# Cross-attention matmul and quantised feed-forward on one core: one ctx part in four on ScalarE and GpSimd, transposes copied by VectorE, a new order of jobs in stage one, and a buffer of its own for tile 1 of stage two

## The chip, the cores and the metric

The kernel runs on one core of one Trainium2 chip. The metric is the device time of one execution in microseconds (us); smaller is better. The kernel before takes 1088.82 us, the median of three runs (1086.21 to 1089.29).

## The reference

```
x:   2 x 1024 x 2048 f32          ctx: 2 x 2048 x 2048 f32
q1 = clip(round(layernorm(x)/s1 + z1), 0, 255);  q2 = clip(round(ctx/s2 + z2), 0, 255)
x  = x + ((q1 - z1)*s1) @ ((q2 - z2)*s2)                      per batch
h  = bf16(layernorm(x))
qg, sg = rowwise int8 of h*inv_gate;  qu, su = rowwise int8 of h*inv_up
gate = (qg @ w_gate.T)*sg*s_wgate;    up = (qu @ w_up.T)*su*s_wup       (1024 columns each)
inter = bf16(clip(silu(gate)*up, -10, 10));  qi, si = rowwise int8 of inter*inv_inter
out = x + (qi @ w_down.T)*si*s_wdown                           (2048 columns)
```

All scales and zero points of the first product are data (`params`); the weights are f32 that hold integers times a spread.

## The kernel before

The kernel is written for each engine apart, with semaphores set by hand. Every engine runs its own list of instructions in order; what stands in the list is set by tables that a step number indexes.

**Stage one, the first product.** The rows of x are 16 tiles of 128 rows (0 to 7 are batch 0, 8 to 15 batch 1). ctx of a batch is cut into 4 chunks of 512 columns, and each chunk into 4 parts of 1 MB (128x2048 f32 in `ctx_stage`): 32 parts in all, 16 for each batch. One *group* is the product of one tile and one chunk: 16 matmuls of 128x512 that add up in one PSUM bank (L1024). There are 64 groups, 32 in each batch, and the *step* `g` of most tables is the number of a group.

A part goes this way: ScalarE's queue loads it (`load_quad`, L414) into one of three stages; VectorE quantises it to 8 bits in one of two `ctx_u8` buffers (`quant_quad`, L715); ScalarE takes 128 off and casts it to f16 into the chunk's slot (`cast_quad`, L423). VectorE adds the four parts of a chunk into `ctx_colacc` (`col_add`, the first pair at L727, the others at L730), TensorE sums that over its partitions with a matrix of ones (L995), ScalarE makes of it the bias of the chunk (`col_bias`, L452), which corrects the product for the zero point, and GpSimd adds it to each group's result (`adjust`, L670) after VectorE has scaled the result and added x (`evacuate`, L756). `quad_at` says at which step a part is quantised and cast, `add_at` when it is added, `colsum_after` behind which group its sum stands, `colbias_at` when the bias is made.

An x tile goes this way: loaded by SP; statistics on VectorE (`row_stats`, L737 and L740); scale and bias of the row on GpSimd (L631 to L635); ScalarE writes it as 8-bit numbers (L431) and casts them to f16 (L439). Tiles 0 to 3 are transposed by TensorE (L1006) into two PSUM banks, and ScalarE copies each half out (`turn_out`, L445). The other tiles are transposed by DMAs that SP issues (L246). `stats_at` and `quantise_at` set the steps.

When all four chunks of a tile are adjusted, SP stores it as x2 to the scratch in HBM (`store_x2`), from where stage two reads it again.

**Stage two, gate and up.** The weights are loaded as f32, scaled (their greatest absolute value is found on ScalarE, L469), and split into a high and a low f16 half (ScalarE L483, VectorE L797). They come in four parts of 512 columns: 0 and 1 first, 2 and 3 later. For each of the 16 tiles there are four *jobs* of 32 matmuls (L1044), one for each part. A tile's data come so: x2 into `bufA` (`load_x2`), statistics (L737), scalars on GpSimd (L642 to L645), layernorm to bf16 on ScalarE (`h_bf16`, L493), times the gate's smoothing on GpSimd *into `bufA`* (L651), greatest absolute value and 8-bit rounding on VectorE (L818, L809), cast to f16 on ScalarE (`cast_q`, L505), and a DMA transpose by SP; then the same for up (L663, L818, L809, L505). One `bufA` serves all tiles, so that tile 1's load waits until tile 0's up values have been rounded.

**Stage three, down,** is of no part in the change; its jobs are interleaved with those of stage two.

Four places set the order around the change: the tables above; the lists of SP (after x tile 7 its transposes and x2 stores alternate); ScalarE's list, in whose opening `cast_quad`, `quantise_x` and `turn_out` alternate; and the list of VectorE behind step 63, which orders the head of stage two by hand.

## Time and profile before

| what | value |
|---|---|
| median of three runs | 1088.82 us |
| the profiled execution's own time | 1088.12 us |
| its span in the trace | 1086.4 us |
| granted TensorE clock, mean over the span | 0.947 of full |
| busy: TensorE, VectorE, ScalarE, GpSimd | 936.9, 675.3, 367.2, 276.8 us |
| from the first step of stage one to its end and the jobs of weights 0 and 1 to those of all four | 28.13 to 477.58 us |
| from there to the end | 608.82 us |

All times in the rows below are microseconds from the span's start, unless marked ns; 1.72 us of the profiled execution lie outside its span. PE is TensorE, DVE VectorE, ACT ScalarE, POOL GpSimd, SP the engine that only issues DMAs. L12 is line 12 of the kernel before. A row of the timeline has the start, the duration, the engine, line and operation, what it writes and reads, and in square brackets the time that the engine was idle ahead of it and what ended that. The names of a family of buffers stand without their numbers (`ctx_slot` for `ctx_slot0` to `ctx_slot3`).

### The profile page before, as it was taken

The numbers are of one execution on the slowest core, as the hardware profiler recorded it, in microseconds if no ns is written. First come the engines' busy times: TensorE is split into PE (matmuls) and PEld (weight loads), VectorE is DVE, ScalarE is ACT, GpSimd is POOL, SyncE is SP. The second block draws the span as 40 slices with busy tenths as digits, with TensorE's granted clock in tenths as the row PEclk, the third lists the DMA queues.
The fourth block names the chain that finished last, engine by engine and source line by source line (L and its number), as shares of the span: only waits on it lengthen the run. The fifth ranks groups of instructions, "written<-read, shape, count | busy, mean of one in ns | idle before, by whom it ended". The sixth has DMA issues, their size and how long they took to land.

```text
span 1086.4 us, 11255 instructions
## 1 busy us (share of the span) xinstructions
PE 936.9 (86%) x4192; PEld 415.2 (38%) x4192; DVE 675.3 (62%) x1006; ACT 367.2 (34%) x289; POOL 276.8 (25%) x247
## 2 busy tenths in 40 slices
PE   0578787899797377799999999999959989999998
PEld 0233333344342132234444444444424434444443
DVE  4447548667395467777777777777564696444444
ACT  3834537547431574222222222222225620000000
POOL 2123643444353302033333333333330000000000
PEclk9989899899898698799999999999979999999999
DMA  8449598985846820333333333333339641795112
GB/s 347 156 152 349 158 352 250 321 354 168 297 155 197 323 79 1 97 87 87 87 86 81 86 88 87 85 83 84 82 85 334 216 147 40 261 341 172 77 74 82
DMA packets 131654, 179.51 MB, mean 165 GB/s; under 512 B 111120, under 2 KB 111120, under 8 KB 113808
## 3 DMA queue, kind: packets, MB, share of 16 engines
q1 hardware_dynamic: 126992, 145.25, 42.2%
q10 hardware_dynamic: 4608, 33.56, 8.2%
q8 instruction: 33, 0.54, 0.2%
q14 instruction: 21, 0.17, 0.0%
HBM read 113.77 MB, written 37.75 MB: 139 GB/s over the span
## 4 chain that ended last, share of the span: by engine, by line
PE 55%; DVE 13%; DMA 10%; ACT 9%; issue 9%; POOL 2%; ACTq 1%; SPq 0%; DVEq 0%; POOLq 0%
PE ps L1044 35%; PE ps L1056 18%; DMA q1T<-x_q 5%; DVE w_slots L797 4%; ACT ctx_slot L423 2%; PE ps L1024 2%; ACT x_i L431 2%; DVE ctx_u L715 2%; ACT x_q L439 1%; DVE small_operands L737 1%; DMA x_tile<-in_x 1%; DMA w_raw<-in_w_gu 1%; DMA w_raw<-in_w_dn 1%; DMA ctx_stage<-in_ctx 1%; ACT w_slots L483 1%
## 5 line engine op out<-in xcount | busy, mean ns | idle before, releaser
L1024 PE MATMUL ps<-ctx_slot,q1T 128*128 128x512 f16 x1024 | 238.3, 396 | 34.4 <-ACT q1T L445 13.4
L1044 PE MATMUL ps<-w_slots,qT_odd 128*128 128x512 f16 x1024 | 231.6, 389 | 35.7 <-issue 35.6
L1044 PE MATMUL ps<-w_slots,qT_even 128*128 128x512 f16 x1024 | 232.3, 390 | 27.0 <-DVE w_slots L797 10.2
L1056 PE MATMUL ps<-w_slots,qiT 128*128 128x512 f16 x1024 | 223.2, 381 | 5.1 <-DVE gate_and_up L839 4.8
L1024 PEld LDWEIGHTS ps<-ctx_slot,q1T 128*128 128x128 f16 x1024 | 102.8, 101 | 166.9 <-issue 17.9
L1044 PEld LDWEIGHTS ps<-w_slots,qT_odd 128*128 128x128 f16 x1024 | 101.6, 100 | 164.9 <-issue 51.4
L1044 PEld LDWEIGHTS ps<-w_slots,qT_even 128*128 128x128 f16 x1024 | 101.7, 100 | 156.9 <-issue 32.7
L1056 PEld LDWEIGHTS ps<-w_slots,qiT 128*128 128x128 f16 x1024 | 100.4, 98 | 127.7 <-DVE w_slots L797 5.3
L670 POOL TENSOR_TENSOR x_tile<-x_tile,col_bias 128x512 f32<-128x512 f32 x64 | 93.8, 1477 | 150.2 <-DVE x_tile L756 87.6
L505 ACT ACTIVATE q_f<-q_i 128x2048 f16<-128x2048 int8 x32 | 61.1, 1910 | 197.6 <-DVE q_i L809 197.6
L818 DVE TENSOR_REDUCE small_operands<-x_and_xs 128x1 f32<-128x2048 f32 x19 | 43.4, 2284 | 112.9 <-POOL x_and_xs L651 108.9
L868 DVE SCALAR_TENSOR_TENSOR down_tmp<-ps,small_operands,down_scales_b 128x512 f32<-128x512 f32 x64 | 48.0, 750 | 98.6 <-PE ps L1056 98.6
L423 ACT ACTIVATE ctx_slot<-ctx_u 128x2048 f16<-128x2048 uint8 x32 | 60.9, 1907 | 93.2 <-DVE ctx_u L715 92.9
L756 DVE SCALAR_TENSOR_TENSOR x_tile<-ps,small_operands,x_tile 128x512 f32<-128x512 f32 x64 | 46.8, 738 | 58.2 <-PE ps L1024 58.0
L797 DVE SCALAR_TENSOR_TENSOR w_slots<-w_raw,small_operands,w_slots 128x1024 f16<-128x1024 f32 x48 | 69.5, 1448 | 16.2 <-ACT w_slots L483 12.7
L651 POOL TENSOR_TENSOR x_and_xs<-h_bf,inv_gate_b 128x2048 f32<-128x2048 bf16 x16 | 65.5, 4092 | 33.2 <-ACT h_bf L493 33.2
L642 POOL TENSOR_SCALAR small_operands<-small_operands 128x1 f32<-128x1 f32 x16 | 3.0, 191 | 278.0 <-DVE small_operands L740 278.0
L483 ACT ACTIVATE w_slots<-w_raw,small_operands 128x1024 f16<-128x1024 f32 x48 | 52.4, 1139 | 29.9 <-DVE small_operands L780 16.7
L493 ACT ACTIVATE h_bf<-x_and_xs,small_operands 128x2048 bf16<-128x2048 f32 x16 | 33.5, 2094 | 73.3 <-POOL small_operands L645 73.3
L663 POOL TENSOR_TENSOR xs_up<-h_bf,inv_up_b 128x2048 f32<-128x2048 bf16 x13 | 53.2, 4095 | 0.0
L737 DVE BATCH_NORM_STATS2 small_operands<-x_and_xs 128x6 f32<-128x512 f32 x64 | 39.5, 681 | 17.4 <-DMA x_and_xs<-x_scratch 17.0
L715 DVE TENSOR_SCALAR ctx_u<-ctx_stage,small_operands 128x2048 uint8<-128x2048 f32 x32 | 47.8, 1496 | 3.6 <-ACT ctx_slot L423 3.5
(86 smaller groups left out, 654.0 us busy)
## 6 DMA issues: line engine op xcount, KB each, us to landing
ctx_stage<-in_ctx ACTq DMA_DIRECT2D x32, 1024.0 KB, 7.4
x_tile<-in_x SPq DMA_DIRECT2D x16, 1024.0 KB, 8.5
x_scratch<-x_tile SPq DMA_DIRECT2D x16, 1024.0 KB, 5.8
w_raw<-in_w_gu SPq DMA_DIRECT2D x16, 1024.0 KB, 10.4
x_and_xs<-x_scratch SPq DMA_DIRECT2D x16, 1024.0 KB, 5.7
x_tile<-x_scratch SPq DMA_DIRECT2D x16, 1024.0 KB, 9.0
out_x<-x_tile SPq DMA_DIRECT2D x15, 1024.0 KB, 5.1
w_raw<-in_w_dn SPq DMA_DIRECT2D x8, 1024.0 KB, 9.1
```

What stands on the lines that cost most here:

```text
L423: nc.scalar.activation(ctx_s[j % 4][:, 4 * kq:4 * kq + 4, :], cu8[:, q % 2, :, :], ACT.Copy, bias=-CENTRE).then_inc(c_cast, 1)
L483: nc.scalar.activation(hi[:, a * 2 * CW:(a + 1) * 2 * CW], raw[:, raw_unit(p, g), a * 2 * CW:(a + 1) * 2 * CW], ACT.Identity, bias=0.0, sc ...
L505: nc.scalar.activation(q16[:, :], q8[:, :], ACT.Copy).then_inc(q16_ready[which], 1)
L651: nc.gpsimd.tensor_tensor(bufA[:, :], hb[:, :], invg_b[:, :], ALU.mult).then_inc(xs_ready[0], 1)
L663: nc.gpsimd.tensor_tensor(dst[:, :], hb[:, :], invu_b[:, :], ALU.mult).then_inc(xs_ready[1], 1)
L670: nc.gpsimd.tensor_tensor(part, part, colb[:, j % 4, :], ALU.add).then_inc(adj_done, 1)
L715: nc.vector.tensor_scalar(cu8[:, q % 2, :, :], stage[q % 3][:, :, :], is2[:, 0:1], qp[:, 3:4], ALU.mult, ALU.add).then_inc(c_quant, 1)
L737: ins = nc.vector.bn_stats(stats[:, 6 * c:6 * c + 6], src[:, c * CW:(c + 1) * CW])
L797: nc.vector.scalar_tensor_tensor(lo[:, cols], raw[:, raw_unit(p, g), cols], wsc[:, p:p + 1], hi[:, cols], ALU.mult, ALU.subtract).then_inc ...
L1024: last = nc.tensor.matmul(ps[:, bank(g), :], q1T[m][:, k, :], ctx_s[j % 4][:, k, :], start=(k == 0), stop=(k == KT - 1))
L1044: last = nc.tensor.matmul(ps[:, bank(S2 + i), :], qT[t % 2][:, which, k, :], wsl[:, unit(p, k // 4), hl, k % 4, :], start=(k == 0 and hl = ...
L1056: last = nc.tensor.matmul(ps[:, bank(S3 + i), :], qiT[t % 8][:, k, :], wsl[:, unit(4 + c, k // 4), hl, k % 4, :], start=(k == 0 and hl == ...
```

## The change

1. **One part in four goes another way.** Of each chunk the fourth part (part number 3 modulo 4) is quantised by ScalarE instead of VectorE, and cast to f16 by GpSimd instead of ScalarE (`cast_last_quad`). Two new semaphores, `c3_quant` and `c3_cast`, go with it; `plain(q)` counts the parts of the old way. The load of a part waits for the one three before it, whichever engine quantised that.
2. **The copies of the transposes of tiles 0 to 3** (`turn_out`) are VectorE's.
3. **Other orders in stage one.** The column additions of batch 0 come up to four groups later, and with them `colsum_after` and `colbias_at`; GpSimd's `adjust` runs up to two groups at a step once their bias is there (`adjust_at`). In ScalarE's opening all four first x tiles stand among parts 0 to 4. The parameters are loaded on GpSimd's queue instead of SP's; x tile 0 is loaded as two halves, one on SP's queue and one on ScalarE's, each first there. On SP three transposes (tiles 4 to 6) stand ahead of the first x2 store.
4. **Stage two.** Tile 1's x2 has a buffer `x2_second` of its own, so its load, statistics and scalars move into steps 61 and 62. VectorE's list behind step 63 puts tile 1's up values ahead of the scale of weights part 2, and the statistics of tile 2 ahead of the splits of part 3.

```
+        x2_b = at("x2_second", c1 + 8, [P, D], fp32)
...
-        add_at = {g + 1: q for g, q in quad_at.items()}
...
-        colsum_after = {2: 0, 5: 1, 9: 2, 13: 3, 25: 4, 29: 5, 33: 6, 37: 7}
+        adds_at = {4: (1,), 5: (2,), 6: (3,), 7: (5,), 8: (6,), 9: (7,), 10: (9, 10), 11: (11,), 12: (13,), 13: (14,), 14: (15,)}
+        adds_at.update({g + 1: (q,) for g, q in quad_at.items() if g >= 20})
...
+        colsum_after = {6: 0, 9: 1, 11: 2, 14: 3, 25: 4, 29: 5, 33: 6, 37: 7}
...
+        def plain(q):
+            return q + 1 - (q + 1) // 4
...
+                elif m == 13:
+                    sp.wait_ge(c3_cast, QUADS // 4)
...
+                if m == 0:
+                    sp.dma_start(X[0][:, 0:D // 2], x_f[0:P, 0:D // 2]).then_inc(x_loaded[0], 16)
+                    return
...
                 elif t == 1:
-                    sp.wait_ge(pe_done, chunk_end[5])
+                    sp.wait_ge(hb_ready, 2)
...
-            for m in range(4):
-                transpose_x(4 + m)
+            for m in range(4, 7):
+                transpose_x(m)
+            store_x2(0)
+            transpose_x(7)
+            for m in range(1, 4):
                 store_x2(m)
...
             def cast_quad(q):
...
+                if kq == 3:
+                    act.wait_ge(c_loaded[q % 3], 16 * (q // 3 + 1))
+                    act.wait_ge(c_cast, plain(q - 2))
+                    nc.scalar.activation(cu8[:, q % 2, :, :], stage[q % 3][:, :, :], ACT.Identity, bias=qp[:, 3:4],
+                                         scale=is2[:, 0:1]).then_inc(c3_quant, 1)
+                    return
...
+            act.dma_start(X[0][:, D // 2:D], x_f[0:P, D // 2:D]).then_inc(x_loaded[0], 16)
             for q in range(3):
                 load_quad(q)
             act.wait_ge(scalars_ready, 1)
+            quantise_x(0)
             cast_quad(0)
-            quantise_x(0)
             cast_quad(1)
-            turn_out(0)
+            quantise_x(1)
             cast_quad(2)
             cast_quad(3)
-            quantise_x(1)
-            turn_out(1)
+            quantise_x(2)
+            cast_quad(4)
+            quantise_x(3)
...
+            def cast_last_quad(j):
+                q = 4 * j + 3
+                pool.wait_ge(c3_quant, j + 1)
+                if j >= 4:
+                    pool.wait_ge(pe_done, chunk_end[j - 4])
+                nc.gpsimd.tensor_scalar(ctx_s[j % 4][:, 12:16, :], cu8[:, q % 2, :, :], -CENTRE, 1.0, ALU.add,
+                                        ALU.mult).then_inc(c3_cast, 1)
...
+            def turn_out(m):
+                for half in range(2):
+                    n = 2 * turned.index(m) + half
+                    dve.wait_ge(pe_turned, n + 1)
+                    nc.vector.tensor_copy(q1T[m][:, 8 * half:8 * half + 8, :].rearrange("p a b -> p (a b)"),
+                                          ps[:, 5 + half, :].bitcast(fp16)).then_inc(turned_out, 1)
...
             sw_scale(1)
-            ln2_stats(1)
             quantise(0, 1)
+            evac_gate(0, 0)
+            quantise(1, 1)
             w_scale(2)
             sw_scale(2)
-            quantise(1, 1)
-            evac_gate(0, 0)
+            evac_up(0, 0)
...
+            ln2_stats(2)
             for g in range(4):
                 w_lo(3, g)
-            ln2_stats(2)
```

**The first place in the order of instructions:** VectorE in the first groups. `x_tile_58` to `x_tile_61` are tiles 0 to 3, and L756 with one of them is the evacuation of the group of this tile; `ctx_stage_55` to `57` are the stages of the parts, `ctx_slot_51` and `52` the slots of chunks 0 and 1. The kernel before:

```order
L737 BN_STATS small_operands<-x_tile_61 128x6 x4
L740 BN_AGGR small_operands<-small_operands 128x2
L730 TENSOR_TENSOR ctx_colacc<-ctx_colacc,ctx_slot_51 128x2048
L756 SCALAR_TENSOR_TENSOR x_tile_58<-ps,small_operands,x_tile_58 128x512
L715 TENSOR_SCALAR ctx_u_92<-ctx_stage_57,small_operands 128x2048
L730 TENSOR_TENSOR ctx_colacc<-ctx_colacc,ctx_slot_51 128x2048
L756 SCALAR_TENSOR_TENSOR x_tile_59<-ps,small_operands,x_tile_59 128x512
L727 TENSOR_TENSOR ctx_colacc<-ctx_slot_52 128x2048
L715 TENSOR_SCALAR ctx_u_92<-ctx_stage_55,small_operands 128x2048
L756 SCALAR_TENSOR_TENSOR x_tile_60<-ps,small_operands,x_tile_60 128x512
L730 TENSOR_TENSOR ctx_colacc<-ctx_colacc,ctx_slot_52 128x2048
L715 TENSOR_SCALAR ctx_u_92<-ctx_stage_56,small_operands 128x2048
```

And the changed kernel, whose lines are other ones (L762 quantises a part, L769 copies a half of a transpose, L779 is the first addition of a chunk, L808 evacuates):

```order
L789 BN_STATS small_operands<-x_tile_61 128x6 x4
L792 BN_AGGR small_operands<-small_operands 128x2
L762 TENSOR_SCALAR ctx_u_92<-ctx_stage_56,small_operands 128x2048
L808 SCALAR_TENSOR_TENSOR x_tile_58<-ps,small_operands,x_tile_58 128x512
L762 TENSOR_SCALAR ctx_u_92<-ctx_stage_57,small_operands 128x2048
L808 SCALAR_TENSOR_TENSOR x_tile_59<-ps,small_operands,x_tile_59 128x512
L762 TENSOR_SCALAR ctx_u_92<-ctx_stage_55,small_operands 128x2048
L769 COPY q1T_76<-ps 128x1024 x2
L808 SCALAR_TENSOR_TENSOR x_tile_60<-ps,small_operands,x_tile_60 128x512
L769 COPY q1T_77<-ps 128x1024 x2
L808 SCALAR_TENSOR_TENSOR x_tile_61<-ps,small_operands,x_tile_61 128x512
L779 TENSOR_TENSOR ctx_colacc<-ctx_slot_51 128x2048
```

The column additions of chunk 0 are gone from between the first evacuations and begin behind group 3; the first addition of chunk 1 (L727), which stood between groups 1 and 2, comes later still. The copies of tiles 2 and 3 stand in VectorE's list, those of tile 2 behind the quantisation of part 6 (`ctx_stage_55`).

**The second place:** ScalarE at chunk 5, in the second batch. L431 and L439 are the 8-bit and the f16 pass of an x tile, L414 the load of a part, L423 the cast of one, L452 the bias. The kernel before:

```order
L414 DMA ctx_stage2_57<-in_ctx 128x2048
L423 ACTIVATE ctx_slot1_52<-ctx_u8_92 128x2048
L431 ACTIVATE x_i8_91<-x_tile9_67,small_operands_134 128x2048
L439 ACTIVATE x_q16_90,small_operands_134<-x_i8_91 128x2048
L414 DMA ctx_stage0_55<-in_ctx 128x2048
L423 ACTIVATE ctx_slot1_52<-ctx_u8_92 128x2048
L414 DMA ctx_stage1_56<-in_ctx 128x2048
L423 ACTIVATE ctx_slot1_52<-ctx_u8_92 128x2048
L452 ACTIVATE col_bias_94<-ps,small_operands_134 128x512
L431 ACTIVATE x_i8_91<-x_tile10_68,small_operands_134 128x2048
L439 ACTIVATE x_q16_90,small_operands_134<-x_i8_91 128x2048
L423 ACTIVATE ctx_slot1_52<-ctx_u8_92 128x2048
```

The changed kernel (L462 and L470 the x tile, L439 the load, L455 the cast, L476 the bias, L446 the new quantisation of a fourth part):

```order
L455 ACTIVATE ctx_slot1_52<-ctx_u8_92 128x2048
L462 ACTIVATE x_i8_91<-x_tile9_67,small_operands_135 128x2048
L470 ACTIVATE x_q16_90,small_operands_135<-x_i8_91 128x2048
L439 DMA ctx_stage0_55<-in_ctx 128x2048
L455 ACTIVATE ctx_slot1_52<-ctx_u8_92 128x2048
L439 DMA ctx_stage1_56<-in_ctx 128x2048
L455 ACTIVATE ctx_slot1_52<-ctx_u8_92 128x2048
L476 ACTIVATE col_bias_94<-ps,small_operands_135 128x512
L462 ACTIVATE x_i8_91<-x_tile10_68,small_operands_135 128x2048
L470 ACTIVATE x_q16_90,small_operands_135<-x_i8_91 128x2048
L446 ACTIVATE ctx_u8_92<-ctx_stage2_57,small_operands_135 128x2048
```

In the place of the chunk's fourth cast, behind x tile 10, stands the quantisation of the fourth part; the cast that completes the chunk is no longer in this list, it is GpSimd's. The number of passes of 2048 columns on ScalarE is the same.

**The third place:** SP at the head of stage two. `q_f16` is the rounded tile; it is transposed once for gate and once for up, into `qT_even` for tile 0 and `qT_odd` for tile 1. The kernel before:

```order
L274 DMA_TRANSPOSE qT_even_98<-q_f16_101 128x16x128
L254 DMA w_raw_49<-in_w_gu 128x2048 x2
L274 DMA_TRANSPOSE qT_even_98<-q_f16_101 128x16x128
L264 DMA x2_and_xs_95<-x2_scratch 128x2048
L250 DMA x2_scratch<-x_tile13_71 128x2048
L250 DMA x2_scratch<-x_tile14_72 128x2048
L254 DMA w_raw_49<-in_w_gu 128x2048 x2
L250 DMA x2_scratch<-x_tile15_73 128x2048
```

The changed kernel:

```order
L284 DMA x2_second_98<-x2_scratch 128x2048
L295 DMA_TRANSPOSE qT_even_99<-q_f16_102 128x16x128
L274 DMA w_raw_49<-in_w_gu 128x2048 x2
L270 DMA x2_scratch<-x_tile13_71 128x2048
L270 DMA x2_scratch<-x_tile14_72 128x2048
L295 DMA_TRANSPOSE qT_even_99<-q_f16_102 128x16x128
L274 DMA w_raw_49<-in_w_gu 128x2048 x2
L270 DMA x2_scratch<-x_tile15_73 128x2048
```

Tile 1's x2 is loaded ahead of tile 0's first transpose, into the new buffer, where it stood behind the second; two x2 stores now stand ahead of the second transpose.

## Rows read from the trace of the kernel before

**Rows 1.** Busy time by stage: stretch, length, PE, PEld, DVE, ACT, POOL, clock, DMA, GB/s.

```profile
28.13:131.63 103.50, 76.67 (x336) 34.01 (x336) 61.54 (x70) 56.26 (x40) 33.98 (x44) 0.90 0.56 202
131.63:149.75 18.12, 13.27 (x53) 5.37 (x54) 2.92 (x4) 6.10 (x5) 5.30 (x6) 0.91 0.89 278
...
329.07:477.58 148.51, 97.80 (x385) 40.34 (x385) 91.74 (x144) 58.28 (x50) 37.27 (x23) 0.83 0.42 132
477.58:1086.40 608.82, 587.66 (x2688) 263.34 (x2688) 381.25 (x592) 136.15 (x109) 111.18 (x72) 0.98 0.42 126
```

**Rows 2.** Timeline of TensorE in stage one; x48 is three groups, x256 sixteen.

```profile
66.86 12.45 PE L1024 MATMUL ps<-ctx_slot,q1T 128*128 128x512 f16 x48 [6.85 <-ACT q1T L445]
...
229.94 55.42 PE L1024 MATMUL ps<-ctx_slot,q1T 128*128 128x512 f16 x256
```

**Rows 3.** Timeline of VectorE and ScalarE in the opening.

```profile
13.64 2.47 DVE L737 BATCH_NORM_STATS2 small_operands<-x_tile 128x6 f32<-128x512 f32 x4 [5.55 <-DMA x_tile<-in_x]
...
20.33 2.09 ACT L431 ACTIVATE x_i<-x_tile,small_operands 128x2048 int8<-128x2048 f32 x1 [0.32 <-POOL small_operands L635]
...
50.29 1.92 ACT L445 ACTIVATE q1T<-ps 128x1024 f16<-128x1024 f16 x2
...
60.12 1.23 DVE L727 TENSOR_TENSOR ctx_colacc<-ctx_slot 128x2048 f16<-128x2048 f16 x1 [11.91 <-PE ps L995]
```

**Rows 4.** Timeline of TensorE in the second batch: the column sums.

```profile
192.09 1.89 PE L995 MATMUL ps<-ctx_colacc,ones 128*128 128x512 f16 x4 [7.35 <-DVE ctx_colacc L730]
...
212.60 1.04 PE L995 MATMUL ps<-ctx_colacc,ones 128*128 128x512 f16 x4 [3.21 <-DVE ctx_colacc L730]
```

**Rows 5.** Timeline of ScalarE, GpSimd and VectorE at the head of stage two.

```profile
340.09 1.91 ACT L505 ACTIVATE q_f<-q_i 128x2048 f16<-128x2048 int8 x1 [8.40 <-DVE q_i L809]
...
355.74 2.09 ACT L493 ACTIVATE h_bf<-x_and_xs,small_operands 128x2048 bf16<-128x2048 f32 x1 [13.74 <-POOL small_operands L645]
...
366.17 4.09 POOL L663 TENSOR_TENSOR x_and_xs<-h_bf,inv_up_b 128x2048 f32<-128x2048 bf16 x1 [4.17 <-DVE q_i L809]
...
374.06 2.28 DVE L818 TENSOR_REDUCE small_operands<-x_and_xs 128x1 f32<-128x2048 f32 x1
```

**Rows 6.** Timeline of TensorE there: first jobs of tile 1, part 3, tile 2.

```profile
372.44 9.79 PE L1044 MATMUL ps<-w_slots,qT_odd 128*128 128x512 f16 x32 [18.98 <-issue]
384.44 8.75 PE L1044 MATMUL ps<-w_slots,qT_odd 128*128 128x512 f16 x32 [2.21 <-issue]
...
417.40 9.51 PE L1044 MATMUL ps<-w_slots,qT_even 128*128 128x512 f16 x32 [6.94 <-DVE w_slots L797]
...
438.18 9.35 PE L1044 MATMUL ps<-w_slots,qT_even 128*128 128x512 f16 x32 [4.36 <-issue]
```

**Rows 7.** Views of two lines of VectorE (ns, least, median, most) and of `ctx_stage`.

```profile
L730 DVE TENSOR_TENSOR ctx_colacc<-ctx_colacc,ctx_slot x16: 1162/1226/2280, 35.3 to 227.8; 128x2048 f16<-128x2048 f16 x16
...
L715 DVE TENSOR_SCALAR ctx_u<-ctx_stage,small_operands x32: 1276/1342/2292, 16.3 to 224.5; 128x2048 uint8<-128x2048 f32 x32
...
DMA to landing us min/median/max: 4.7/7.4/17.1
```

**Rows 8.** Lines apart by shape, 0 to 330 us: count, busy us, mean ns, idle.

```profile
L431 ACT ACTIVATE x_i<-x_tile,small_operands 128x2048 int8<-128x2048 f32 x16 | 33.4, 2085 | 13.9 <-POOL small_operands L635 13.6
L439 ACT ACTIVATE x_q<-x_i 128x2048 f16<-128x2048 int8 x16 | 30.6, 1910 | 8.9 <-DMA q1T<-x_q 8.5
...
L445 ACT ACTIVATE q1T<-ps 128x1024 f16<-128x1024 f16 x8 | 7.7, 1011 | 1.1 <-PE ps L1006 1.1
```

**Rows 9.** The costliest groups of the page, the whole span: columns as in rows 8.

```profile
L423 ACT ACTIVATE ctx_slot<-ctx_u 128x2048 f16<-128x2048 uint8 x32 | 60.9, 1907 | 93.2 <-DVE ctx_u L715 92.9
...
L651 POOL TENSOR_TENSOR x_and_xs<-h_bf,inv_gate_b 128x2048 f32<-128x2048 bf16 x16 | 65.5, 4092 | 33.2 <-ACT h_bf L493 33.2
```

**Rows 10.** Timeline of VectorE in the second batch: its first pass and last addition.

```profile
149.75 1.34 DVE L715 TENSOR_SCALAR ctx_u<-ctx_stage,small_operands 128x2048 uint8<-128x2048 f32 x1
...
227.78 1.23 DVE L730 TENSOR_TENSOR ctx_colacc<-ctx_colacc,ctx_slot 128x2048 f16<-128x2048 f16 x1 [1.31 <-ACT ctx_slot L423]
```

More of the change, by code:

```diff
@@ L417, in cast_quad @@
                 j, kq = q // 4, q % 4
-                act.wait_ge(c_quant, q + 1)
-                if q + 3 < QUADS:
-                    load_quad(q + 3)
+                if kq == 3:
[4 more added lines that the diff above has]
+                    return
+                act.wait_ge(c_quant, plain(q))
+                for ahead in ((q + 2, q + 3) if kq == 0 and q else (q + 3,)):
+                    if ahead < QUADS and (kq < 2 or ahead % 4 != 2):
+                        load_quad(ahead)
                 if j >= 4:
```

135 lines of the change are left out of this document (75 added, 60 removed).

## The prediction

> **What bounds the kernel now.** I read first the busy time by stage, then TensorE's timeline with the work that ended each of its waits, then the timelines of the engines named there. After 477.58 us TensorE is busy 587.66 of 608.82 us [rows 1]; nothing that the change touches runs there, so what comes off before that point comes off the end. Ahead of it, TensorE is busy 76.67 of 103.50 us in the first sixteen groups and 97.80 of 148.51 us at the head of stage two, at a mean granted clock of 0.90 and 0.83. A group without a wait costs 55.42/16 = 3.46 us [rows 2].
>
> In the first sixteen groups the bound is a loop between VectorE and ScalarE. ScalarE casts the parts, quantises four x tiles and copies their transposes; it ends the copies of the third tile at 50.29 + 1.92 = 52.21 us [rows 3]. The copies of the fourth stand behind the cast of part 5, which waits for VectorE, which stood 11.91 us in a column addition until the first column sum had left `acc` [rows 3]. So group 3 starts at 66.86 us, after 6.85 us without work [rows 2]. In the second batch the column sums are late: TensorE waits 7.35 and 3.21 us for `ctx_colacc` [rows 4]. At the head of stage two, tile 1's x2 cannot be loaded until tile 0 has left `bufA`: tile 0's last cast ends at 340.09 + 1.91 = 342.00 us, tile 1's bf16 pass starts at 355.74 [rows 5], and its first job comes 18.98 us after TensorE fell idle [rows 6].
>
> **The change part by part.** All on the profiled execution's clock (1088.12 us; the median of three runs is 0.70 above it).
>
> *Opening.* VectorE's constants are done 5.55 us before tile 0 lands at 13.64 [rows 3], so at 8.09. Tile 0 now comes as two half loads, each first on its queue. A full part takes 4.7 us at least and 7.4 in the median [rows 7]; the halves land between 4.7 and, as before, 13.64. I take 8.5, the median and a microsecond for the issue, since half of the bytes stand ahead. The parameters move to GpSimd's queue; I cost that at nothing, because VectorE had 5.55 us to spare; if they come with the old tile load, the gain of 5.1 us is gone. From 8.5 the first x pass starts 20.33 − 13.64 = 6.7 us later, at 15.2 instead of 20.33 [rows 3].
>
> From there ScalarE has four x tiles at 2.085 + 1.910 = 4.0 us [rows 8], four casts at 1.907 [rows 9], and one quantisation of a part, priced as the same-shaped x pass, 2.1: 25.7 us in all, so 40.9 at the earliest. The copies are VectorE's now; from PSUM, 1024 columns, ScalarE took 1.011 [rows 8]; I take 1.0, between 0.7 and 2.3 (the slow VectorE pass of 2048 [rows 7]). In VectorE's new list the quantisation of part 6 stands ahead of the copies of tile 2 (the first place in the order of instructions). Part 6 is loaded when ScalarE reaches part 4, after three x tiles, three casts and its quantisation: 15.2 + 12.0 + 5.7 + 2.1 = 35.0, with hand-overs 35.4; it lands 7.4 later, at 42.8; quantised at 44.2, copies at 46.2, group 2 with tile 3's transposes inside (partly at the low clock) to 52.2, evacuation and copies of tile 3 to 55. **Group 3 starts at 55 instead of 66.86: −11.9.**
>
> *Groups 3 to 15.* Thirteen groups take 45.0, four column sums at 1.04 [rows 4] 4.2, a first half group at the low clock 1.7 more; I add 2.3 for small waits for GpSimd's last parts and 2 for VectorE passes that meet GpSimd: 110 instead of 131.63. **−21.6 so far.** The column additions moved up to four groups later are hidden by VectorE's waits for TensorE; what is late next is the bias, hence GpSimd's adjusts, hence the x2 stores, which SP now issues behind three transposes instead of between them. Groups 16 to 19 then take 4 × 3.46 plus 2 of waits for transposes, 15.9 instead of 18.12 [rows 1]. Group 20's first VectorE pass is at 126.6 instead of 149.75 [rows 10]: **−23.1.**
>
> *The second batch.* From that pass to the last column addition it takes 227.78 + 1.23 − 149.75 = 79.3 us [rows 10], for sixteen parts. ScalarE is nearly always at work here. Of every chunk, the fourth part now goes ScalarE (2.1), GpSimd, VectorE's addition, where the cast of 1.907 alone stood between ScalarE's list and the addition. The GpSimd cast is not in the trace. Bounds: 4.092 us, its two-input pass over 2048 columns, and half of it, 2.05, for one input [rows 9]. I take 3.0, the middle, since the type conversion from 8 bits is unknown. So 2.1 + 3.0 − 1.9 = 3.2 more for chunks 4 and 5, where an x tile fills ScalarE (the second place there), and about 1.0 for chunks 6 and 7, where VectorE's pass of 1.3 and its hand-over fall away: **+8.4**, paid by TensorE in longer waits for the column sums. Between 0 and +13.
>
> The Trainium skill, GPSIMD Engine Reference, Engine selection, sends elementwise work to VectorE, with one-input work on GpSimd roughly at line rate; by that the cast would be an estimated 2.3 us, and the sum 2.8 lower. No row of this trace has such an operation.
>
> Behind it SP loads x tile 13 only when GpSimd's last cast is done, and the first weights stand behind that load on SP: **+2**, between 0 and +3, at the tile 15 end of the stage.
>
> *Stage two.* Tile 1 has its own buffer; its load and statistics lie in steps 58 to 61, where VectorE waits for GpSimd anyway. Its bf16 pass can follow tile 0's last cast: 342.00 instead of 355.74, −13.7, and the same chain behind it brings the first job to 358.7 instead of 372.44 [rows 6]. The second job gains more: its data were done at 366.17 + 4.09 = 370.26, VectorE took them at 374.06 because the scale of weights part 2 stood ahead [rows 5]; that is now behind: 17.5, 366.9 instead of 384.44. Weights part 2 follows with it. Part 3 is put off by the statistics of tile 2, which stood behind it (a pass of 2.47 [rows 3], 2.7 with its sum): its first job at 417.40 − 17.5 + 2.7 = 402.6; two jobs of 9.5 [rows 6] and, at the full clock, 2 × 3.46 = 6.9 bring tile 2 to 419 instead of 438.18 [rows 6]: **−19**, between −13.7 and −21. The transposes of tile 0's up values now stand on SP behind two x2 stores; I cost that at nothing, since TensorE waits there until 358.7; with that cover gone it would be a microsecond.
>
> Sum: −23.1 + 8.4 + 2 − 19 = −31.7, so 1056.4 on the profiled clock and 1057 on the median's.
>
> **The rivals.**
>
> *GpSimd's cast is quick* (2.05 us, one operand): four chunks are 0.95 better each, 1053. For it: one input. Against: 8-bit source. The Trainium skill's rule above is this case. 15%.
>
> *GpSimd and VectorE get in each other's way.* VectorE's column addition takes 1.226 us in the median and 2.280 at worst, the part's quantisation 1.342 and 2.292 [rows 7]: the long ones lie beside GpSimd's adjusts. If two passes per chunk are hit beside each cast, 8 × 2 × 1.0 = 16, less the 2 allowed: 1071. The Trainium skill, GPSIMD Engine Reference, Specifications, says that GpSimd shares its SBUF interfaces with VectorE's two-input passes; by that rule, the trace agrees with 2.280 against 1.226. Against: VectorE mostly waits in these stretches. 17%.
>
> *The opening is not earlier*: parameters or halves land with the old 13.64: 1062. 10%.
>
> *Stage two gains only the load*, 13.7: 1062. For it: weights part 2 may be bound by its own passes. 12%.
>
> *Slower: the cast itself becomes the bound.* Each microsecond over 3.0 lies on the column sum, and on TensorE's last quarter of a group, once per chunk; eight chunks eat 31.7 when the cast takes 7.0 us. At 8.2, twice the two-input pass [rows 9], it is 8 × 5.2 = 41.6, so 1098. For it: no row shows GpSimd converting 8-bit data. Against: its 2048-column passes keep to 4.09. 6%.
>
> **How the numbers follow.** The forecast has 40%, the rivals 15, 17, 10, 12 and 6. The low end is a quick cast (−4), −21 in stage two (−2), nothing lost to meetings and weights (−4), and not all at once: 1045. The high end takes in the meetings with a cast of 4.1 (4 × 1.1): 1076. Outside lie the slow cast and some 12% on the edges. A measurement here can tell 0.3% (3.3 us) from no change; all but the last case are far beyond it: faster 0.93, same 0.02, slower 0.05.
>
> **What would show it.** In the new profile: group 3 at 55 and group 16 at 110; GpSimd's 128x2048 cast of uint8 at 3.0; waits for column sums in batch two longer than 7.35 and 3.21; tile 1's first stage-two job 14 us earlier against tile 0's. I am wrong where the cast is over 5 us, where part 6 is not what tile 2's copies wait for, or where the time after 477 us is not shifted whole.

## The result and the profile after

The changed kernel takes **1055.32 us** (median of four runs, 1053.20 to 1058.52) against 1088.73; the ratio is 0.970, interval 0.9671 to 0.9729. The forecast was 1057 in a range of 1045 to 1076. The profiled execution is the longest of the four (1058.52 us, span 1056.8), so the two traces differ by 29.6 us and the medians by 33.4; the readings below go by the traces.

The busy time by stage, columns as in [rows 1], the stretches cut at the same events: the start of group 0, the end of group 16, VectorE's first pass of the second batch, the last column sum, the end of stage one, TensorE's steady part, the end.

```profile
22.73:112.00 89.27, 74.93 (x337) 33.34 (x338) 60.43 (x74) 54.00 (x38) 37.03 (x46) 0.90 0.62 229
112.00:126.52 14.52, 11.45 (x54) 4.82 (x52) 2.92 (x4) 3.98 (x3) 9.18 (x8) 1.00 0.91 292
126.52:217.74 91.22, 71.57 (x302) 30.57 (x301) 55.55 (x63) 48.20 (x31) 45.52 (x41) 0.89 0.90 307
...
317.83:446.82 128.99, 98.50 (x384) 40.70 (x385) 89.47 (x143) 58.17 (x50) 38.37 (x23) 0.85 0.48 144
446.82:1056.80 609.98, 589.26 (x2688) 263.91 (x2688) 381.26 (x592) 136.16 (x109) 111.22 (x72) 0.98 0.41 126
```

Up to the second batch 23.2 us are gained (126.52 against 149.75 in [rows 10]). The second batch gives 11 back: 91.22 us to the end of its last column sum, where it was 80.19 (149.75 to 229.94, where the long row of [rows 2] starts). The head of stage two is shorter by 19.5, and the steady part, 609.98 against 608.82 [rows 1], comes earlier whole but for 1.2. The second batch in the trace before, by its busy times, and the two of its column sums that [rows 4] do not show:

```profile
149.75:229.94 80.19, 67.88 (x301) 29.61 (x300) 59.52 (x67) 47.80 (x31) 36.16 (x38) 0.94 0.90 318
```

```profile
169.90 1.04 PE L995 MATMUL ps<-ctx_colacc,ones 128*128 128x512 f16 x4
...
229.07 1.04 PE L995 MATMUL ps<-ctx_colacc,ones 128*128 128x512 f16 x4 [1.62 <-DVE ctx_colacc L730]
```

TensorE's timeline of the changed kernel: the first row is group 0's last quarter with half of group 1, the second begins with group 3, the next four are the column sums of the second batch, and then stage two's first jobs (tile 0 gate and up, tile 1 gate and up, part 3, tile 2).

```profile
33.38 5.30 PE L1079 MATMUL ps<-ctx_slot,q1T 128*128 128x512 f16 x12 [2.08 <-POOL ctx_slot L698]
...
53.20 13.99 PE L1079 MATMUL ps<-ctx_slot,q1T 128*128 128x512 f16 x64 [2.04 <-DVE q1T L769]
...
151.28 1.89 PE L1048 MATMUL ps<-ctx_colacc,ones 128*128 128x512 f16 x4 [4.74 <-DVE ctx_colacc L782]
...
176.24 1.89 PE L1048 MATMUL ps<-ctx_colacc,ones 128*128 128x512 f16 x4 [8.09 <-DVE ctx_colacc L782]
...
197.88 1.89 PE L1048 MATMUL ps<-ctx_colacc,ones 128*128 128x512 f16 x4 [5.29 <-DVE ctx_colacc L782]
...
216.86 1.04 PE L1048 MATMUL ps<-ctx_colacc,ones 128*128 128x512 f16 x4 [1.52 <-DVE ctx_colacc L782]
...
323.99 9.77 PE L1099 MATMUL ps<-w_slots,qT_even 128*128 128x512 f16 x32 [6.17 <-DMA qT_even<-q_f]
337.80 9.69 PE L1099 MATMUL ps<-w_slots,qT_even 128*128 128x512 f16 x32 [4.04 <-issue]
351.58 9.63 PE L1099 MATMUL ps<-w_slots,qT_odd 128*128 128x512 f16 x32 [4.09 <-issue]
363.29 8.75 PE L1099 MATMUL ps<-w_slots,qT_odd 128*128 128x512 f16 x32 [2.08 <-DVE w_slots L849]
...
392.14 9.84 PE L1099 MATMUL ps<-w_slots,qT_even 128*128 128x512 f16 x32 [6.28 <-DVE w_slots L849]
...
408.72 7.07 PE L1099 MATMUL ps<-w_slots,qT_even 128*128 128x512 f16 x32
```

Group 3 starts at 53.20 instead of 66.86 [rows 2]. The column sums that waited 7.35 and 3.21 us [rows 4] now wait 8.09 and 5.29; three of the four sums take 1.89 us where the fourth takes 1.04, in a stretch whose granted clock is 0.89 (0.94 in the trace before). Tile 1's first job comes 20.9 us earlier than in [rows 6], tile 2's first 29.5.

The lines apart by shape, 0 to 330 us, columns as in [rows 8]: the new passes.

```profile
L446 ACT ACTIVATE ctx_u<-ctx_stage,small_operands 128x2048 uint8<-128x2048 f32 x8 | 16.6, 2080 | 0.0
L698 POOL TENSOR_SCALAR ctx_slot<-ctx_u 128x2048 f16<-128x2048 uint8 x8 | 15.9, 1991 | 72.9 <-ACT ctx_u L446 72.9
...
L769 DVE COPY q1T<-ps 128x1024 f16<-128x1024 f16 x8 | 5.2, 685 | 4.0 <-PE ps L1059 4.0
```

ScalarE's quantisation costs what an x pass costs. GpSimd's cast takes 1.99 us in the mean and 1.90 in seven of eight, and GpSimd waited 72.9 us for ScalarE ahead of the eight: it stands ready when its part comes. The copies take 0.685, where ScalarE took 1.011 [rows 8].

Chunk 5 in the second batch, timeline of ScalarE, GpSimd and VectorE (three answers, one kernel):

```profile
166.84 2.08 ACT L462 ACTIVATE x_i<-x_tile,small_operands 128x2048 int8<-128x2048 f32 x1
168.95 1.91 ACT L470 ACTIVATE x_q<-x_i 128x2048 f16<-128x2048 int8 x1
...
170.86 2.08 ACT L446 ACTIVATE ctx_u<-ctx_stage,small_operands 128x2048 uint8<-128x2048 f32 x1
...
173.03 1.90 POOL L698 TENSOR_SCALAR ctx_slot<-ctx_u 128x2048 f16<-128x2048 uint8 x1 [11.38 <-ACT ctx_u L446]
...
174.96 1.23 DVE L782 TENSOR_TENSOR ctx_colacc<-ctx_colacc,ctx_slot 128x2048 f16<-128x2048 f16 x1 [4.06 <-POOL ctx_slot L698]
176.10 1.34 DVE L762 TENSOR_SCALAR ctx_u<-ctx_stage,small_operands 128x2048 uint8<-128x2048 f32 x1
```

The way of the fourth part is to be read here end to end: behind x tile 10's two passes ScalarE quantises (2.08), GpSimd casts (1.90), VectorE, which stood 4.06 us, adds, and only then quantises the first part of the next chunk. Before, one cast of 1.91 stood where now 2.08 and 1.90 stand.

### The profile page after: what moved, and what is told of

Read it like the earlier page. It is cut to its first block, busy times and chain, and to the rows that moved or that the text cites. A ratio compares the mean times of both kernels' runs of the same rounds, so it can differ in the third digit from the quotient of the medians.

```text
span 1056.8 us, 11253 instructions
## 1 busy us (share of the span) xinstructions
PE 939.6 (89%) x4192; PEld 416.0 (39%) x4192; DVE 666.1 (63%) x1006; ACT 360.4 (34%) x281; POOL 295.3 (28%) x256
## 4 chain that ended last, share of the span: by engine, by line
PE 58%; DVE 12%; issue 10%; DMA 8%; POOL 5%; ACT 5%; ACTq 0%; SPq 0%; DVEq 0%; POOLq 0%
PE ps L1099 36%; PE ps L1111 19%; DVE w_slots L849 5%; POOL x_tile L691 3%; PE ps L1079 3%; DMA ctx_stage<-in_ctx 2%; DVE small_operands L789 2%; DMA q1T<-x_q 2%; ACT x_i L462 1%; DMA w_raw<-in_w_gu 1%; DMA x_tile<-in_x 1%; DMA w_raw<-in_w_dn 1%; DVE ctx_u L762 1%; POOL ctx_slot L698 1%; DMA qT_odd<-q_f 1%
## 5 line engine op out<-in xcount | busy, mean ns | idle before, releaser
L808 DVE SCALAR_TENSOR_TENSOR x_tile<-ps,small_operands,x_tile 128x512 f32<-128x512 f32 x64 | 46.6, 734 | 57.1 <-PE ps L1079 56.9
L455 ACT ACTIVATE ctx_slot<-ctx_u 128x2048 f16<-128x2048 uint8 x24 | 45.5, 1905 | 74.4 <-DVE ctx_u L762 48.3
L507 ACT ACTIVATE w_slots<-w_raw,small_operands 128x1024 f16<-128x1024 f32 x48 | 52.4, 1139 | 30.2 <-DVE small_operands L832 17.4
L925 DVE SCALAR_TENSOR_TENSOR x_tile<-x_tile,small_operands,down_tmp 128x512 f32<-128x512 f32 x64 | 48.1, 752 | 2.3
L789 DVE BATCH_NORM_STATS2 small_operands<-x_and_xs 128x6 f32<-128x512 f32 x60 | 37.1, 681 | 8.7 <-DMA x_and_xs<-x_scratch 8.3
```

What stands on the lines that cost most here:

```text
L507: nc.scalar.activation(hi[:, a * 2 * CW:(a + 1) * 2 * CW], raw[:, raw_unit(p, g), a * 2 * CW:(a + 1) * 2 * CW], ACT.Identity, bias=0.0, sc ...
L789: ins = nc.vector.bn_stats(stats[:, 6 * c:6 * c + 6], src[:, c * CW:(c + 1) * CW])
L925: nc.vector.scalar_tensor_tensor(part, part, rterm[:, t:t + 1], tmp[:, i % 2, :], ALU.add, ALU.add).then_inc(res_done, 1)
```

## The experiments

Each kernel ran beside the kernel before on the same chip, whose medians were 1087.0 to 1087.5. The ratios are to that. A time is uncertain by 3 to 4.5 us (the interval of its ratio), so a difference of two of these kernels by some 5; rows of a trace are of one execution.

### The two halves of the change apart

The stage-two part alone, put into the kernel before (the buffer and the new order of SP, ScalarE, GpSimd and VectorE at the head of stage two):

```
+        x2_b = at("x2_second", c1 + 8, [P, D], fp32)
...
+                if g == 61:
+                    ln2_stats(1)
...
-            ln2_stats(1)
             quantise(0, 1)
+            evac_gate(0, 0)
+            quantise(1, 1)
             w_scale(2)
```

> The kernel before with the stage-two part of the change alone (own buffer for tile 1's x2, the new order at the head of stage two). Theory (the parts add up; in the traces of before and after the head of stage two gained 18.7 us between the first job of stage two and the place from which TensorE is steady): 1088.7 - 18.7 = 1070, between 1067 and 1073, ratio 0.983. Rival (the gain there hangs on what stage one does, and alone it is the load of tile 1 only, 13.7): 1075.

Measured: 1068.14 us, ratio 0.9821 (0.979 to 0.9853), 19.1 less than before.

And the changed kernel with exactly that undone:

> The changed kernel with the head of stage two as it was before. Theory (the parts add up, stage one is worth 12.1 us at its end): 1088.7 - 12.1 = 1076.6, between 1073 and 1079. Rival (the earlier end of stage one only makes stage two wait longer for its weights): within 3 us of before, 1086.

Measured: 1071.59 us, ratio 0.9874 (0.9832 to 0.9915), 15.6 less, 1.4 below the range that was expected and within the uncertainty of it. The two add up to 34.7, and the change gained 33.4: within the intervals the halves add up, and no loss of stage one's gain on its way to the end is seen.

### The opening: tile 0 in halves, and the copies

Undone in the changed kernel, one at a time. First the halves and the queue of the parameters:

```
-            act.dma_start(X[0][:, D // 2:D], x_f[0:P, D // 2:D]).then_inc(x_loaded[0], 16)
...
-            pool.dma_start(qp[:, :], params.partition_broadcast(P)).then_inc(params_in, 16)
...
+            sp.dma_start(qp[:, :], params.partition_broadcast(P)).then_inc(params_in, 16)
```

> The changed kernel; x tile 0 comes in one load on SP's queue and the parameters ahead of it there, as before. Theory (the opening gains what x tile 0's first pass gained, 13.64 - 10.05 = 3.6 us, and all of it is handed on to the end): 1059, between 1057 and 1062. Rival (it is made up again by the waits in the first groups or the second batch): within 1.5 us of 1055.

Measured: 1061.05 us, ratio 0.9745 (0.9714 to 0.9776): the opening's loads, halves and parameters together, are worth 5.7 by the medians, hardly clear of the noise (the two intervals just overlap). Its first x pass starts at 13.57 and group 3 at 56.47, 3.3 later than in the changed kernel; the rest of the 5.7 lies within the two medians' intervals.

Then the eight copies, on ScalarE again:

```
             cast_quad(1)
+            turn_out(0)
             quantise_x(1)
             cast_quad(2)
             cast_quad(3)
+            turn_out(1)
             quantise_x(2)
...
+                if g in (1, 2):
+                    turn_out(g + 1)
```

> The changed kernel with the eight copies of the transposes on ScalarE again, at the places in its list that belong to them. Theory (ScalarE's list is the bound of the opening, each tile's two copies cost it 1.92 us and a wait for TensorE's transposes, where VectorE has gaps): group 3 from 53.2 to about 61, the end +5 to +10, 1060 to 1065. Rival (ScalarE waits for VectorE there anyway and the copies fit into its gaps): 1054 to 1057.

Measured: 1062.38 us, ratio 0.977 (0.9755 to 0.9784): 7.1 slower by the medians, as the theory had it, 4.2 by the two traces. The step in between did not come: TensorE's first column sum, behind group 6, is at 68.56 against 67.02, 1.5 later and not 8, and the second batch begins at 129.63, 3.1 later. TensorE's timeline of the opening:

```profile
25.95 3.60 PE L1079 MATMUL ps<-ctx_slot,q1T 128*128 128x512 f16 x8 [3.47 <-ACT q1T L476]
...
49.02 3.24 PE L1079 MATMUL ps<-ctx_slot,q1T 128*128 128x512 f16 x8 [5.07 <-ACT q1T L476]
```

The waits for ScalarE's copies are back. Group 2 starts at 49.02, where VectorE's copies let it start at 44.98; most of that is made up by group 3. What the rest of the 7.1 is was not found.

### The new path in the second batch

Only the first batch keeps the new path:

```
         def plain(q):
-            return q + 1 - (q + 1) // 4
+            return q + 1 - min((q + 1) // 4, MOVED)
...
+    MOVED = 4
```

> The changed kernel, but in the second batch all four parts of a chunk go by VectorE and ScalarE as before; the first batch keeps the new path. Theory (in the second batch ScalarE's quantisation of 2.08 us and GpSimd's cast of 1.90 us stand one behind the other on the way to the column sum, where one cast of 1.91 stood, 2.1 us for each of four chunks, and the passes that meet GpSimd come on top): 1055.3 - 8 = 1047, between 1045 and 1050; the waits of TensorE for the column sums fall back to about 7 and 3 us. Rival (the second batch is late because of loads, x tile 8 first of all, and not because of the path): 1053 to 1056.

Measured: 1053.85 us, ratio 0.9699 (0.9662 to 0.9736). By its time the theory fell and the rival held. The trace shows what happened (timeline of TensorE, then of ScalarE):

```profile
147.66 1.04 PE L1050 MATMUL ps<-ctx_colacc,ones 128*128 128x512 f16 x4 [2.99 <-DVE ctx_colacc L784]
...
179.76 1.89 PE L1050 MATMUL ps<-ctx_colacc,ones 128*128 128x512 f16 x4 [17.25 <-DVE ctx_colacc L784]
...
200.26 1.04 PE L1050 MATMUL ps<-ctx_colacc,ones 128*128 128x512 f16 x4 [3.49 <-DVE ctx_colacc L784]
...
216.72 1.04 PE L1050 MATMUL ps<-ctx_colacc,ones 128*128 128x512 f16 x4
...
163.36 1.91 ACT L472 ACTIVATE x_q<-x_i 128x2048 f16<-128x2048 int8 x1 [10.13 <-DMA q1T<-x_q]
```

Its second batch began at 124.66. Chunks 6 and 7 are shorter (20.5 and 16.5 us between the sums, against 21.6 and 19.0 in the changed kernel), but in chunk 5 tile 9's f16 pass stood 10.13 us until tile 8's DMA transpose had landed, 19.1 us after its issue. In this execution a new wait ate what the old path gave.

The second way to shorten the loop is VectorE's order:

```
+                if ahead:
+                    quant_quad(quad_at[g])
                 for q in adds_at.get(g, ()):
                     if q % 4:
                         col_add(q)
```

> The changed kernel; in the second batch VectorE quantises the first part of the next chunk ahead of the addition of the fourth part, not behind it. Theory (VectorE's list is the loop: it stands idle until GpSimd's cast is done, 3 to 4 us a chunk, with the next chunk's first part behind it; ahead of the addition, that part and its cast come about 4.6 us sooner at three chunk borders): 3 x 4.6 = 14 at most, about 10 after what TensorE itself needs: 1045, between 1042 and 1050. Rival (ScalarE's list or the loads are the loop, VectorE's order is slack): 1053 to 1056.

Measured: 1052.18 us, ratio 0.9674 (0.9641 to 0.9707), whose interval overlaps the changed kernel's: a gain of some 3 us at most is not told apart from none. VectorE's order is not the loop. The sums of chunks 5 to 7 still wait 7.46, 4.45 and 0 us.

Both together, with the old path in chunk 4 too or not, tell the transpose apart from the path:

```
+    MOVED = 5
```

> The changed kernel; the new path for chunks 0 to 4, the old path for chunks 5 to 7, and in the second batch the next chunk's first quantisation ahead of the fourth addition. Theory (each of the last three chunks is 1 to 3 us shorter on the old path, as in the two runs before, and chunk 4 on the new path keeps ScalarE's loads off tile 8's transpose, which took 19.1 us with the old path there and 8 with the new): batch two from its first pass to the last addition about 78 us instead of 90.3, 1046, between 1043 and 1050. Rival (the loads bind the batch whichever way the parts go): 1052 as with the new order alone.

Measured: **1048.21 us**, ratio 0.9634 (0.961 to 0.9659): clear of the changed kernel's interval. The second batch took 83.2 us from its first pass to its last sum (122.98 to 206.21): less than the changed kernel's 90.3, but not the 78 expected.

> The changed kernel with the old path in the whole second batch, and the next chunk's first quantisation ahead of the fourth addition. It differs from the run above in chunk 4 alone. Theory (the old path in chunk 4 sends ScalarE's loads earlier, and tile 8's DMA transpose stands in them): the stall of 10 us before tile 9's f16 pass comes again, and the time is about 1052, between 1049 and 1055. Rival (the long transpose was an accident of one execution): about 1043, better than the run above by some 2.

Measured: 1055.95 us, ratio 0.9703 (0.9677 to 0.973). The stall came again (the view of `q1T`, 130 to 165 us, then ScalarE's timeline):

```profile
DMA to landing us min/median/max: 20.0/20.0/20.0
```

```profile
163.18 1.91 ACT L472 ACTIVATE x_q<-x_i 128x2048 f16<-128x2048 int8 x1 [11.62 <-DMA q1T<-x_q]
```

Its cause was tried by moving one load:

```
-                for ahead in ((q + 2, q + 3) if q and moved(q - 1) else (q + 3,)):
-                    if ahead < QUADS:
+                for ahead in ((q + 2, q + 3) if q == 20 or q and moved(q - 1) else (q + 3,)):
+                    if ahead < QUADS and q != 19:
```

> The kernel with the old path in the whole second batch and the next chunk's first quantisation ahead (the one that measured 1055.95), with one load moved: part 22 is loaded with the cast of part 20, together with part 23, and not with the cast of part 19, so that no load of ScalarE's queue is issued in the last microseconds ahead of tile 8's transpose. Theory (that load is what tile 8's transpose of 20.0 us stands in): the wait of 11.6 us before tile 9's f16 pass is gone, about 1045, between 1042 and 1050. Rival (the transpose is long because of the loads before it, of x tiles and parts together): 1056, the wait stays over 8 us.

Measured: 1049.09 us, ratio 0.9639 (0.9613 to 0.9665). 6.9 us of the expected 11 came back, and the wait ahead of tile 9's f16 pass shrank from 11.62 to 4.23; but three transposes near it then took 8.7 to 13.2 us. So that load matters. It is not the whole cause, as the kernel without the new path shows below, which issues it with the same cast.

### The price of the cast, and the whole path undone

GpSimd casts each fourth part of the second batch twice:

```
+                if j >= 4:
+                    link(nc.gpsimd.tensor_scalar(ctx_s[j % 4][:, 12:16, :], cu8[:, q % 2, :, :], -CENTRE, 1.0, ALU.add,
+                                                 ALU.mult))
```

> The changed kernel; in the second batch GpSimd casts each chunk's fourth part twice, one behind the other. Theory (the cast of 1.90 us lies whole on the way to the column sum and to the next chunk): 4 x (1.9 + 0.1) = +8, 1063, between 1060 and 1066. Rival (it lies beside other waits, the loads are the bound): within 2 us of 1055.

Measured: 1062.93 us, ratio 0.9773 (0.9739 to 0.9807), 7.6 more, as much as four casts of 1.90, though a difference of this size is known to some 5 us only. In the trace the second batch takes 100.2 us to its last sum (124.64 to 224.80) instead of 90.3. So the cast is paid there, and not hidden beside other waits.

Last, no part takes the new path at all, and the rest of the change stays:

```
+    MOVED = 0
...
-            cast_last_quad(0)
             ln1_scalars(3)
...
             ln1_stats(2)
+            quant_quad(3)
             turn_out(1)
```

> The changed kernel with no part on the new path: all 32 parts by VectorE and ScalarE as before, everything else of the change kept (copies on VectorE, the orders, the halves, tile 1's buffer). Compared with the kernel that has the old path in the second batch alone (1053.85, whose second batch began at 124.66 us); the two differ in the first batch. Theory (in the first batch too the new path only lengthens the way of a chunk's fourth part; what gained there are the copies, the orders and the earlier tile 0): the second batch begins within 2 us of 124.7, and the time is within 3 us of 1053.85. Rival (the new path frees VectorE in the opening, whose copies would else stand behind four more quantisations of 1.34 us): the second batch begins at 129 or later, 1058 or more.

Measured: **1046.52 us** (1044.91 to 1050.25), ratio 0.9623 (0.9596 to 0.9651). It is 8.8 us faster than the changed kernel. TensorE's timeline, and VectorE's first pass of the second batch:

```profile
148.00 1.04 PE L1050 MATMUL ps<-ctx_colacc,ones 128*128 128x512 f16 x4 [2.67 <-DVE ctx_colacc L783]
...
172.39 1.89 PE L1050 MATMUL ps<-ctx_colacc,ones 128*128 128x512 f16 x4 [9.53 <-DVE ctx_colacc L783]
...
192.89 1.04 PE L1050 MATMUL ps<-ctx_colacc,ones 128*128 128x512 f16 x4 [2.92 <-DVE ctx_colacc L783]
...
209.36 1.04 PE L1050 MATMUL ps<-ctx_colacc,ones 128*128 128x512 f16 x4 [1.62 <-DVE ctx_colacc L783]
...
125.32 1.34 DVE L763 TENSOR_SCALAR ctx_u<-ctx_stage,small_operands 128x2048 uint8<-128x2048 f32 x1
```

The first batch ends where it ended: 125.32 against 126.52 with the new path and 124.66 in the kernel that differs from this one there alone. So the new path gains nothing in the first batch, and in the second it costs: 84.0 us from the first pass to the last sum instead of 90.3. Chunk by chunk, from sum to sum, the undone kernel stands against the kernel before at +2.5, +2.2, 0 and 0. The 2.5 of chunk 4 are not the path's: VectorE waits for x tile 8 here too (2.45 us, 2.52 in the changed kernel). The theory held for the first batch. Its bound for the time (within 3 us of 1053.85) did not. The trace has tile 9 waiting 2.41 us for tile 8's transpose and not 10.13, which is also the 2.2 of chunk 5:

```profile
155.98 1.91 ACT L472 ACTIVATE x_q<-x_i 128x2048 f16<-128x2048 int8 x1 [2.41 <-DMA q1T<-x_q]
```

The two kernels' loads are not quite the same there. With a new-path part 15 ahead of it, the cast of part 16 issues the loads of parts 18 and 19 together (at 126.03 in the kernel of 1053.85); here part 18 was loaded with the cast of part 15, at 89.91, and one load goes with part 16 (126.75). So between the second batch's first pass and tile 8's transpose ScalarE's queue issues five loads of 1 MB in the two kernels whose transpose took 19.1 and 20.0 us, and four in every other kernel here, where it took 13.2 at most; from 120 to 145 us the DMA engines are busy throughout in this kernel and in that of 1053.85 (share 1.0). This fits the runs above, but no run moved part 18's load alone: why that transpose is long stays open.

### Two stores ahead of a transpose

```
+            transpose_q(1, 0)
             store_x2(13)
             store_x2(14)
-            transpose_q(1, 0)
```

> The changed kernel with tile 0's second transpose on SP ahead of the stores of tiles 13 and 14 again, as before. Theory (the prediction costed the swap at nothing: tile 1's own data come later than tile 0's second job in any case): 1055.3, within 2 us. Rival (the transpose took 6.14 us among the stores and loads, held SP, and with it the last weights of part 2): 1050 to 1053.

Measured: 1057.89 us, ratio 0.9723 (0.9695 to 0.9751), no difference. TensorE's timeline of this kernel:

```profile
333.28 7.07 PE L1099 MATMUL ps<-w_slots,qT_even 128*128 128x512 f16 x32 [0.96 <-issue]
352.17 9.61 PE L1099 MATMUL ps<-w_slots,qT_odd 128*128 128x512 f16 x32 [11.82 <-issue]
```

Tile 0's second job is 4.5 us earlier than the changed kernel's 337.80, and the wait for tile 1 longer by 7.7; tile 1 comes at 352.17, as it did. The cover that the prediction named was there.

## Why the prediction was right, and where it was not

The time came within 2 us of the forecast, and the sum by its terms reads so, forecast and trace: up to the second batch −23.1 and −23.2; the second batch +8.4 and +11.0; the weights behind it +2 and +0.1; stage two −19 and −18.7 (first job to the steady part, 141.50 us before, 122.83 now); the steady part 0 and +1.2. Together −31.7 and −29.6. The stages and the directions are as forecast. That the sums came so near is in part luck: several steps behind them were wrong, and their errors cancel. (The low end of the range, too, was added wrong: 1057 − 4 − 2 − 4 is 1047, not 1045.)

**The opening.** The halves were to land at 8.5. They landed 4.6 and 5.0 us after their issue at 0.8 and did not decide: the parameters, moved to GpSimd's queue and costed at nothing, landed last.

```profile
8.84 0.15 DVE L739 TENSOR_SCALAR small_operands<-small_operands 128x1 f32<-128x1 f32 x1 [8.84 <-DMA small_operands<-in_params]
...
10.05 2.43 DVE L789 BATCH_NORM_STATS2 small_operands<-x_tile 128x6 f32<-128x512 f32 x4
```

On SP's queue, in the kernel with that undone, they were there at 6.74. "VectorE had 5.55 us to spare" was true of the old tile load only; once the tile came early, the spare was gone, and VectorE's first x pass is at 10.05, so that 3.6 of the 5.1 us were had there, and 4.5 at ScalarE's first x pass (15.80, where 15.2 was forecast). The copies were cheaper than forecast: 0.685 us, under the lower bound of 0.7, instead of 1.0.

The wait that the prediction put ahead of tile 2's copies was the wrong one, and it had named this as a sign of being wrong. Part 6 was not late from its load, which was issued at 34.43 (35.4 forecast) and landed 4.7 us later, not 7.4:

```profile
41.72 0.75 DVE L808 SCALAR_TENSOR_TENSOR x_tile<-ps,small_operands,x_tile 128x512 f32<-128x512 f32 x1 [4.41 <-PE ps L1079]
42.39 1.34 DVE L762 TENSOR_SCALAR ctx_u<-ctx_stage,small_operands 128x2048 uint8<-128x2048 f32 x1
43.64 1.28 DVE L769 COPY q1T<-ps 128x1024 f16<-128x1024 f16 x2
```

VectorE stood 4.41 us in the evacuation of group 1, ahead of part 6 in its list, and then took part 6 without a wait. Group 1 was late because group 0's last quarter had stood 2.08 us for GpSimd's cast and tile 2's transposes lie inside group 1; the twelve matmuls behind that wait took 5.30 us, at a granted clock of 0.50, where sixteen without a wait take 3.46. The end of the copies, forecast 46.2, came at 44.92, with the copies at 1.28 instead of 2.0; the number came near for another reason than the one given.

**A stretch was named wrong.** The window of 28.13 to 131.63 us [rows 1] holds seventeen groups, not sixteen: 336 matmuls are 17 x 16, 48 transposes and 16 of column sums. "110 instead of 131.63" set the end of group 15 against the end of group 16 and overstated that gain by one group, 3.5 us. The next line sets groups 16 to 19 against a stretch of groups 17 to 19 in the same way. Its end, VectorE's first pass of the second batch, is the same event on both sides, so the −23.1 is not touched. Group 16 was to start at 110; it did at about 108.5 (an estimate: 112.00 less one group of 3.46).

**The second batch: the cause right, its price wrong.** The failed step is the term for GpSimd's cast, 3.0 us between 2.05 and 4.09. It took 1.90, below the lower bound: half of a two-input pass is no floor for a pass with one input. With 1.90 the prediction's own sum would have been 2.1 for chunks 4 and 5 and nothing for 6 and 7, 4.2 in all. It was 11.0, chunk by chunk +4.6, +2.8, +1.1 and +2.5. The reading under the term, that ScalarE is nearly always at work there, was wrong as well: it was busy 47.80 of the 80.19 us. Three things came on top. First, ScalarE's 2.08 lies on the way in every chunk, so that chunks 6 and 7, whose VectorE pass was to fall away, paid too; with the path undone they cost nothing more than before. Second, chunk 4 waited for x tile 8, whose load, behind the x2 stores on SP, had been issued from 122.41 on, 11 us ahead:

```profile
133.83 2.47 DVE L789 BATCH_NORM_STATS2 small_operands<-x_tile 128x6 f32<-128x512 f32 x4 [2.52 <-DMA x_tile<-in_x]
...
214.53 2.27 DVE L782 TENSOR_TENSOR ctx_colacc<-ctx_colacc,ctx_slot 128x2048 f16<-128x2048 f16 x1 [2.66 <-POOL ctx_slot L698]
```

Third, the second row: in chunks 6 and 7 the fourth addition runs beside GpSimd's adjusts and takes 2.27 us instead of 1.23. That is the mechanism of the rival of GpSimd and VectorE in each other's way, but not its price: VectorE's additions and quantisations of parts take over 2 us six times in this trace, and eight times in the trace before. The Trainium skill, GPSIMD Engine Reference, Specifications, says that the two engines share their SBUF interfaces, with contention where VectorE has two inputs in SBUF or runs in a two-port mode; the trace agrees with 2.27 against 1.23. The same page's section Engine selection sends elementwise work to VectorE with one-input work on GpSimd about as fast; the measured cast was under the 2.3 us estimated from it, so its duration was no reason against the move. The kernel without the new path is the better one all the same: of the 11.0, 2.5 are the wait for x tile 8, which stays. The other 8.5 are put down to the chain; 6.3 came back in the kernel without the path, in spite of its own wait of 2.41.

The rival of the quick cast, 1053, had its condition come true. Its price holds as well, since the doubled cast shows that the cast's time is paid, but what the forecast left out of the chain cost more than the quick cast gave back. The slower rival's price, that each microsecond of the cast is paid once per chunk, fits the doubled cast in the four chunks of the second batch; its condition, a cast of 7 us, was far off.

**Stage two: the sum right, the way other.** Tile 1's first job gained 8.8 us over tile 0's, not 13.7, and its second 9.1, not 17.5. The bf16 pass itself came 14.6 earlier by the same measure. The failed step is "the same chain behind it": the transpose in that chain was slower, 7.97 us on SP a few microseconds behind the weight loads, so that from its issue to the job it took 10.2 us and not 4.4, and ScalarE's next cast stood 4.95 us for it (SP's timeline and ScalarE's).

```profile
341.40 7.97 SPq L295 DMA_TRANSPOSE qT_odd<-q_f  x1
...
351.57 1.91 ACT L529 ACTIVATE q_f<-q_i 128x2048 f16<-128x2048 int8 x1 [4.95 <-DMA qT_odd<-q_f]
```

In the trace before, the same transpose took 1.71 us, 20 us after the loads. Most of what was lost there came back ahead of part 3, by a wait that the prediction had not listed. VectorE's scale of weights part 3 stood for ScalarE in the trace before (the first row); in the changed kernel VectorE waits only for tile 1's second job (the second row), and the scale follows.

```profile
400.69 0.16 DVE L762 TENSOR_REDUCE small_operands<-small_operands 128x1 f32<-128x4 f32 x1 [3.61 <-ACT abs_junk_late L469]
...
372.08 0.75 DVE L891 SCALAR_TENSOR_TENSOR gate_and_up<-ps,small_operands,gate_up_scales_b 128x512 f32<-128x512 f32 x1 [3.36 <-PE ps L1099]
```

So part 3's first job is 13.2 earlier, relative to tile 0's first job, where 14.8 was forecast, and tile 2's first job follows part 3's without a wait, at 408.72, as forecast: −17.4 instead of −19.2.

**What the change is made of**, by undoing one part at a time, as far as such parts add up: the stage-two part 16 to 19 us, the copies 7.1, the early tile 0 5.7, the new path −8.8. These make 20 to 23 of 33.4; the other 10 to 13 are left to the orders of the additions, the adjusts and the x tiles in the first batch, which were not tried by themselves. The prediction never asked whether the first batch needs the new path; it took the whole of stage one's gain as one piece. Of the signs that it gave, group 3, group 16 and the longer waits for the column sums came; the cast of 3.0, tile 1's first job 14 us earlier and part 6 as what tile 2's copies wait for did not.

## What to carry to other kernels

When a change moves a step to an idle engine, price the chain that ends in the wait, not the engine that is relieved: ScalarE, GpSimd and VectorE one behind the other lengthen the way by 2.1 us a chunk by their durations, and more by the waits, although each had time to spare. Undo the named part of a change by itself: here the part that stands first in the change costs 8.8 us, and the moves around it carry the gain. And a cover ("5.55 us to spare") holds against the old arrival only; ask again what comes last when the arrival itself is moved.
